# Post-norm attention and expert layer: features per half, first-norm statistics per row tile, transposes in pairs of tiles

## The chip, the cores and the metric

The kernel runs on one core of a Trainium2 chip. The time is device microseconds of that core from start to end of one execution; the median of several executions counts. Engines are called TensorE (PE in the rows), VectorE (DVE), ScalarE (ACT), GpSimd (POOL) and SyncE (SP, which only issues transfers here).

## What is computed

The input is 4 batches of 512 tokens with 256 features. The first half is attention with 16 heads of 16, mixed by a gate with a linear attention; the second half is an expert layer (8 experts, two per token, plus a shared one). Both end in a residual and a norm.

```python
q = x @ Wq.T ; k = x @ Wk.T ; v = x @ Wv.T           # then rotary positions on q, k
k_feat = elu(k) + 1 ; q_feat = elu(q) + 1
memory = einsum('bhsd,bhse->bhde', k_feat, v)
mem_out = (q_feat @ memory) / (q_feat @ k_feat.sum)  # linear attention
attn = softmax(q k^T * scale) v
x = layernorm(x + (g * mem_out + (1 - g) * attn) @ Wo.T)
w, idx = top_k(softmax(x @ gate_weight.T), 2)        # normed to sum 1
y = sum_k w_k * expert[idx_k](x) + shared(x)         # silu(x wg) * (x wu) @ wd
x = layernorm(x + y)
```

## The kernel before

**Units and queues.** Everything runs in an order written out by hand. A loop goes over 16 groups (4 batches of 4 groups of 4 heads), each with 16 units (4 tiles of 128 rows by 4 heads). In unit u TensorE multiplies a 128 x 512 tile of scores into one of the banks, and VectorE takes its row maxima (L1712). 33 units later TensorE multiplies the same scores again with the maxima taken off (L956), ScalarE takes the exponential (L1172), and every fourth unit TensorE multiplies four heads with the values (L823). From unit 33 on the first kind of score has three banks, so its product for unit n waits until the maximum of unit n - 3 is taken.

**Stages.** Between the units each engine runs named stages. Tables give each stage an iteration and a unit (`PROJECT` for batches 2 and 3, L96; `PROJECT_SECOND` and `PROJECT_FIRST` for batches 1 and 0; `FINISH`, `FINISH_THIRD`, `LAST_FINISH` for the end of a batch, L109 to L111; `WEIGHTS`, L118, for the weights' split into two halves of a number). All engines walk the same timetable, and each runs its own part of a stage after its work for that unit. Every engine executes in order, so what stands ahead in its queue holds up what follows. TensorE issues the scores of two units together, at even units. Stages that write one of two shared banks take turns: a turn opens when the one two before it was taken. Those named in `HALVED`, if last in their unit, are done by TensorE in two parts, one per unit, and read a unit later; `xt1`, `k1`, `kt1`, `ct1` are read a unit later too.

**Around the change.** The features elu + 1 of q and k are built from an exponential and a relu on ScalarE (`exp_q.0`, `relu_q.0` and so on, per half of 512 columns) and one VectorE operation for both halves, `feature` (L491 to L495, stages `feat_q`, `feat_k`). `kt0`, `kt1` transpose k's features, `memory` and `mem0` to `mem3` are the linear attention. At the end of a batch `ct0`, `ct1` transpose the attention's output, `wo0`, `wo1` project two row tiles each (L750). On VectorE a `wo` adds the residual (L1366), takes bn_stats of its two tiles (L1369) and their aggregates (L1372), and only then counts the bank as taken. `ln_guess` (L1666 to L1668) makes the first guess of 1/sqrt for four tiles, `ln_apply` on GpSimd does three Newton steps (L1261 to L1264) and norms the four row tiles (L1270); the semaphore `normed_attn` goes up once after the fourth. SP stores the rows, and `xt0`, `xt1` on TensorE (L757) transpose two tiles each after that semaphore. VectorE copies them (L1377), ScalarE and GpSimd split them (`x_high0`, `x_high1`, L1111 and L1289), `logits` (L776) gives the router's input.

**Other names.** `maxt` transposes the maxima; VectorE negates them (L1353), GpSimd splits them (L1279, L1280), SP writes them into the score operand. `low_q`, `low_k` are splits on GpSimd (L501). `xs_high`, `xs_low` split the next inputs (L1094, L1283); the first waits for `v1` of the batch before. `w_high` (ScalarE, L1124) and `w_low` (VectorE, L1679) split the experts' weights. `pos` and what follows it is routing of batches 0 to 2 (round 0). After the loop 46 expert tiles run step by step (`t_xt`, `t_gu` L868, `t_ht` L881, `t_y` L893), with shared products (L788) and their 16 down products (`DOWN_AT`, L839) between; GpSimd gathers rows (L1205) and scatters results (L1212). At the end VectorE combines (L1614) and takes the second norm's statistics (L1621, L1622), which is one row tile at a time.

Of the kernel before, what the change touches and what calls it, by code (L numbers as in the profile page):

```python
# [104 lines left out]
PROJECT_FIRST = {'feat_q': (3, 1), 'low_q.1': (3, 0), 'low_k.1': (3, 13), 'exp_k': (3, 4), 'relu_k': (4, 8), 'feat_k': (4, 9), 'kt0': (4, 12), 'kt1': (4, 13), 'memory': (5, 1), 'mem0': (5, 5), 'mem1': (5, 10), 'mem2': (5, 15), 'mem3': (6, 0)}  # L105
# [177 lines left out]
def build_block(nc, y_pairs, x, xT, wqT, wkT, wvT, woT, gate, cos, sin, blockmask, ident, gwT, route, counting,  # L283
# [8 lines left out]
    with ExitStack() as ctx:  # L292
# [3 lines left out]
        def sem(name):  # L296
            return ctx.enter_context(nc.semaphore(name))
# [1472 lines left out]
```

## Time and profile before

| | before |
|---|---|
| median of 3 runs | 494.76 us (493.95 to 496.36) |
| the profiled execution | 494.26 us, of which the span of instructions is 492.4 us |
| TensorE busy | 432.5 us (88%) |
| VectorE busy | 370.5 us (75%) |
| ScalarE busy | 301.8 us (61%) |
| GpSimd busy | 212.6 us (43%) |
| mean granted clock of TensorE | 0.944 of full |
| bytes moved | 38.05 MB |

All times in rows are microseconds from the start of the span unless marked ns. The loop lies between about 24 and 316 us, the expert tiles between 337 and 474 us. Matmul durations are of pipelined instructions and overlap. Register, branch and transfer-issuing instructions are not counted as busy. The granted clock is given as a share: 1.00 is 2.4 GHz, 0.50 is 1.2 GHz.

### The profile page before, as it was taken

The numbers are of one execution on the slowest core, as the hardware profiler recorded it, in microseconds if no ns is written. First come the engines' busy times: TensorE is split into PE (matmuls) and PEld (weight loads), VectorE is DVE, ScalarE is ACT, GpSimd is POOL, SyncE is SP. The second block draws the span as 40 slices with busy tenths as digits, with TensorE's granted clock in tenths as the row PEclk, the third lists the DMA queues.
The fourth block names the chain that finished last, engine by engine and source line by source line (L and its number), as shares of the span: only waits on it lengthen the run. The fifth ranks groups of instructions, "written<-read, shape, count | busy, mean of one in ns | idle before, by whom it ended". The sixth has DMA issues, their size and how long they took to land.

```text
span 492.4 us, 9017 instructions
## 1 busy us (share of the span) xinstructions
PE 432.5 (88%) x2716; PEld 218.8 (44%) x2716; DVE 370.5 (75%) x888; ACT 301.8 (61%) x613; POOL 212.6 (43%) x254
## 2 busy tenths in 40 slices
PE   8699889999989999789977888899999999999920
PEld 3434222432423443334412342356777687776710
DVE  2689869687787777888799958977655787447985
ACT  1433678577758578756786638755356555565561
POOL 7027801277064466161120331062577666774032
PEclk9969789999989999999899969999999999999975
DMA  6246010101112400101103131021032222327746
GB/s 203 64 135 223 6 61 1 64 10 54 55 41 65 162 2 13 43 13 47 62 1 120 38 81 43 2 66 37 29 117 77 85 78 78 105 79 178 226 127 198
DMA packets 29521, 38.05 MB, mean 77 GB/s; under 512 B 5671, under 2 KB 24843, under 8 KB 29387
## 3 DMA queue, kind: packets, MB, share of 16 engines
q1 hardware_dynamic: 25155, 27.05, 17.4%
q0 software_dynamic: 4080, 10.23, 7.6%
q8 instruction: 24, 0.39, 0.3%
q10 hardware_dynamic: 240, 0.20, 0.2%
q14 instruction: 22, 0.18, 0.1%
HBM read 21.72 MB, written 10.22 MB: 65 GB/s over the span
## 4 chain that ended last, share of the span: by engine, by line
PE 60%; DVE 20%; issue 5%; POOL 5%; ACT 4%; DMA 4%; SPq 1%; ACTq 0%; POOLq 0%; DVEq 0%
PE bank L823 8%; PE bank L939 7%; PE bank L868 6%; PE bank L788 5%; PE bank L956 4%; DVE mx L1712 4%; PE bank L893 4%; PE bank L659 3%; PE bank L750 3%; PE bank L654 2%; PE bank L839 2%; ACT probs_w L1172 2%; PE bank L729 2%; PE bank L776 2%; PE bank L722 2%
## 5 line engine op out<-in xcount | busy, mean ns | idle before, releaser
L1712 DVE TENSOR_REDUCE mx<-bank 128x1 f32<-128x512 f32 x256 | 162.7, 680 | 23.8 <-PE bank L939 23.2
L1172 ACT ACTIVATE probs_w<-bank 128x512 f32<-128x512 f32 x256 | 141.4, 599 | 45.3 <-PE bank L956 44.6
L939 PE MATMUL bank<-stack 48*128 48x512 f16 x256 | 85.0, 407 | 19.1 <-DVE mx L1712 14.9
L956 PE MATMUL bank<-stack 50*128 50x512 f16 x256 | 88.1, 403 | 9.0 <-ACT probs_w L1172 8.5
L823 PE MATMUL bank<-probs_w,v_sb 128*32 128x512 f32 x512 | 73.2, 646 | 0.7 <-ACT probs_w L1172 0.7
L939 PEld LDWEIGHTS bank<-stack 48*128 48x128 f16 x256 | 17.8, 95 | 88.1 <-DVE mx L1712 58.9
L868 PE MATMUL bank<-work,stack 128*128 x276 | 48.9, 313 | 2.5 <-issue 1.3
L1041 ACT ACTIVATE stack<-bank 128x176 f32<-128x176 f32 x46 | 14.6, 317 | 42.4 <-PE bank L868 42.3
L1212 POOL DMA_INDIRECT y_pairs<-stack,pair_sb x31 | 31.3, 1011 | 19.5 <-ACT stack L1059 11.5
L893 PE MATMUL bank<-probs_w,stack 88*128 x276 | 37.8, 272 | 0.8 <-ACT stack L1059 0.8
L1245 POOL TENSOR_TENSOR work<-work,cs_sb 128x1024 f32<-128x1024 f32 x12 | 28.0, 2354 | 24.3 <-ACT work L1004 24.2
L956 PEld LDWEIGHTS bank<-stack 50*128 50x128 f16 x256 | 19.7, 94 | 42.0 <-ACT probs_w L1172 37.2
L1256 POOL TENSOR_TENSOR c_tok<-c_tok,mem_tok 128x256 f32<-128x256 f32 x16 | 11.7, 729 | 55.8 <-DVE c_tok L1362 55.7
L1279 POOL CAST mpart<-mneg 16x128 f16<-16x128 f32 x16 | 5.7, 354 | 65.5 <-DVE mneg L1353 65.5
L868 PEld LDWEIGHTS bank<-work,stack 128*128 128x128 f16 x276 | 25.7, 97 | 18.2 <-issue 7.2
L1059 ACT ACTIVATE stack<-bank,zero_sb,share_sb 128x256 f32<-128x256 f32 x46 | 25.9, 564 | 11.4 <-PE bank L893 11.2
L788 PE MATMUL bank<-xT_sb,work 128*128 128x512 f16 (+1 forms) x144 | 32.6, 379 | 0.0
L1598 DVE SCALAR_TENSOR_TENSOR stack<-bank,stack 128x176 f32<-128x176 f32 x46 | 15.4, 335 | 21.9 <-ACT stack L1041 20.4
L893 PEld LDWEIGHTS bank<-probs_w,stack 88*128 88x128 f16 x276 | 26.4, 97 | 4.4 <-issue 1.1
L501 POOL TENSOR_TENSOR work<-work 128x1024 f16<-128x1024 f32 (+1 forms) x8 | 15.3, 1923 | 20.0 <-ACT work L1150 20.0
L788 PEld LDWEIGHTS bank<-xT_sb,work 128*128 128x128 f16 (+1 forms) x144 | 15.0, 106 | 14.9 <-issue 0.8
L1150 ACT ACTIVATE work<-work 128x512 f16<-128x512 f32 x16 | 9.8, 628 | 18.6 <-DVE work L1320 13.0
(204 smaller groups left out, 787.2 us busy)
## 6 DMA issues: line engine op xcount, KB each, us to landing
stack<-work SPq DMA_DIRECT2D x93, 64.0 KB, 2.6
stack<-wguT SPq DMA_DIRECT2D x5, 704.0 KB, 4.4
v_sb<-y_pairs SPq DMA_DIRECT2D x12, 256.0 KB, 4.4
xT_sb<-xT SPq DMA_DIRECT2D x4, 512.0 KB, 6.6
x_sb<-x SPq DMA_DIRECT2D x1, 2048.0 KB, 8.5
x_rows<-x_sb SPq DMA_DIRECT2D x4, 512.0 KB, 3.5
out<-x_sb SPq DMA_DIRECT2D x16, 128.0 KB, 2.7
y_rows<-stack SPq DMA_DIRECT2D x15, 128.0 KB, 2.3
```

Of the source, the lines that this page charges most:

```text
L788: ins = nc.tensor.matmul(dst[0:R, :], ws_sb[:, jw, o:o + R], xpair[b][:, jx, c, :], start=(c == 0 and p == 0), stop=(c == HC - 1 and p == 2))
L823: ins = nc.tensor.matmul(ps_o[32 * h:32 * h + 32, :], v_sb[:, b % 2, t, (G % GB) * HG + h, :], probs[:, (HG * m + h) % 8, :], start=(t == ...
L868: ins = nc.tensor.matmul(gu_bank(j)[:, 0:GU], xg[j % 2][:, jx, c, :], wr_sb[c][:, jw, bass.ds(expert[j] * GU, GU)], start=(c == 0 and p == ...
L893: ins = nc.tensor.matmul(ps_y, ht[j % 2][0:FH, jh, k, :], wd_sb[0:FH, jw, bass.ds(expert[j] * (2 * H) + k * H, H)], start=(k == 0 and p == ...
L939: nc.tensor.matmul(banks[max_bank(n)][:, :], qk[r0:r0 + KS, 0, i % RING, h // ROW_GROUPS, t * P:(t + 1) * P], qk[r0:r0 + KS, 1, i % RING, ...
L956: nc.tensor.matmul(banks[bank][:, :], qk[r0:r1, 1, j % RING, h // ROW_GROUPS, t * P:(t + 1) * P], qk[r0:r1, 0, j % RING, h // ROW_GROUPS, ...
L1059: nc.scalar.activation(y_sb[j % YRING], ps_y, ACT.Identity, scale=share_sb[:, j:j + 1], bias=zero_sb[:, 0:1]).then_inc(yt_taken, 1)
L1172: nc.scalar.activation(probs[:, n % 8, :], banks[score_bank(n)][:, :], ACT.Exp, scale=SCALE)\
L1212: nc.gpsimd.indirect_dma_start(y_pairs, bass.IndirectOffsetOnAxis(ap=pair_sb[:, j:j + 1], axis=0), y_sb[j % YRING], None, bounds_check=2 * ...
L1245: ins = nc.gpsimd.tensor_tensor(prod[:, 2 * n:2 * n + 2, :], rot[w], cs_sb[:, n, :].unsqueeze(1).broadcast_to([P, HC, S]), ALU.mult)
L1598: nc.vector.scalar_tensor_tensor(out=h_tok[j % 2], in0=gu_bank(j)[:, F:GU], scalar=1.0 / WSCALE, in1=g_tok[j % 2], op0=ALU.mult, op1=ALU.m ...
L1712: nc.vector.tensor_reduce(mx[:, i % 2, max_column(h, t):max_column(h, t) + 1], banks[max_bank(n)][:, :], AX_X, ALU.max)\
```

## The change

The two feature operations of each batch become four, one per half of 512 columns, each with a place of its own; the semaphore that counts them counts halves. On VectorE `wo0` and `wo1` only add the residual and give the bank back. The statistics become four stages `rows0` to `rows3`, one bn_stats and one aggregate per row tile, placed behind `wo1` in batches 0 and 1, and two before and two behind it in batches 2 and 3; `ln_guess` waits for all four by a new semaphore. GpSimd counts `normed_attn` up after each of its four row tiles; `xt0` waits for two of them, `xt1` for four, the store on SP for four. Several dozen places in the tables move, most by one to four units. The tables below are cut to the entries that differ.

```diff
--- before.py
+++ after.py
@@ tables of PROJECT (batches 2 and 3), changed entries only
-'relu_q.1': (2, 9), 'feat_q': (2, 10), 'relu_k.0': (2, 12), 'relu_k.1': (3, 3), 'feat_k': (3, 3), 'v1': (3, 11)
+'relu_q.1': (2, 11), 'feat_q.0': (2, 10), 'feat_q.1': (2, 11), 'relu_k.0': (2, 14), 'relu_k.1': (3, 1), 'feat_k.0': (3, 3), 'feat_k.1': (3, 4), 'v1': (3, 9)
@@ PROJECT_SECOND (batch 1), changed entries only
-'split1_q.1': (2, 11), 'k0': (2, 5), 'split1_k.1': (3, 6), 'feat_q': (3, 9), 'low_k': (3, 12), 'feat_k': (4, 4), 'mem2': (6, 7)
+'split1_q.1': (2, 12), 'k0': (2, 6), 'split1_k.1': (3, 10), 'feat_q.0': (3, 9), 'feat_q.1': (3, 10), 'low_k': (3, 13), 'feat_k.0': (4, 2), 'feat_k.1': (4, 5), 'mem2': (6, 4)
@@ PROJECT_FIRST (batch 0), changed entries only
-'feat_q': (3, 1), 'low_q.1': (3, 0), 'low_k.1': (3, 13), 'feat_k': (4, 9)
+'feat_q.0': (3, 2), 'feat_q.1': (3, 2), 'low_q.1': (3, 2), 'low_k.1': (4, 3), 'feat_k.0': (4, 6), 'feat_k.1': (4, 10)
@@ FINISH (batches 0 and 1), FINISH_THIRD (batch 2), LAST_FINISH (batch 3), changed entries only
-FINISH 'wo0': (1, 0), 'wo1': (1, 0), 'xt1': (2, 0), 'x_high1': (3, 1)
+FINISH 'wo0': (0, 15), 'rows0': (1, 1), 'rows1': (1, 1), 'wo1': (1, 0), 'rows2': (1, 1), 'rows3': (1, 2), 'xt1': (2, 4), 'x_high1': (3, 2)
-FINISH_THIRD 'ct1': (0, 15), 'ln_guess': (1, 3)
+FINISH_THIRD 'ct1': (0, 11), 'rows0': (1, 1), 'rows1': (1, 1), 'rows2': (1, 2), 'rows3': (1, 3), 'ln_guess': (1, 4)
-LAST_FINISH 2: ('wo0',), 3: ('wo1', 'ln_guess', 'ln_apply')
+LAST_FINISH 2: ('wo0', 'rows0', 'rows1'), 3: ('wo1', 'rows2', 'rows3', 'ln_guess', 'ln_apply')
@@ WEIGHTS, PROJECTION_WEIGHTS, ROUTING, LAST_ROUTING, DOWN_AT, changed entries only
-('w_high', 0): ((13, 7), ...), ('w_high', 1): ((13, 8),), ('w_low', 1): ((14, 1),), ('w_high', 2): ((13, 13), ...), ('w_low', 2): ((14, 3), (14, 6)), ('w_high', 3): (..., (14, 3)), ('w_low', 5): ((15, 7), (15, 10))
+('w_high', 0): ((13, 4), ...), ('w_high', 1): ((13, 11),), ('w_low', 1): ((14, 2),), ('w_high', 2): ((13, 12), ...), ('w_low', 2): ((14, 2), (14, 2)), ('w_high', 3): (..., (14, 4)), ('w_low', 5): ((15, 6), (15, 11))
-('pw_high', 0): (0, 7), ('pw_low', 0): (0, 7), ('pw_high', 1): (0, 13), ('pw_low', 1): (2, 7)
+('pw_high', 0): (0, 8), ('pw_low', 0): (0, 6), ('pw_high', 1): (0, 11), ('pw_low', 1): (2, 11)
-('shares', 0): (16, 5), ('pos', 0): (16, 9), ('slots', 0): (17, 4), ('lo_hot1', 0): (17, 6), LAST_ROUTING 13: ('shares',)
+('shares', 0): (16, 4), ('pos', 0): (16, 11), ('slots', 0): (17, 2), ('lo_hot1', 0): (17, 7), LAST_ROUTING 14: ('shares',)
-DOWN_AT = {0: (2, 3, 4, 5), ..., 3: (24, 32, 36, 43)}
+DOWN_AT = {0: (3, 4, 5, 6), ..., 3: (24, 29, 38, 44)}
@@ feature
-            eng.wait_ge(elu_parts, HC * (2 * b + w + 1))
-            nc_eng.scalar_tensor_tensor(out=feat[w], in0=exp_r, scalar=1.0, in1=feat[w], op0=ALU.min, op1=ALU.add)\
+            w, cs, done = split_step(of, b)
+            eng.wait_ge(elu_parts, HC * (b + w) + done)
+            nc_eng.scalar_tensor_tensor(out=feat[w][:, cs, :], in0=exp_r[:, cs, :], scalar=1.0, in1=feat[w][:, cs, :], op0=ALU.min, op1=ALU.add)\
                 .then_inc(feat_ready, 1)
@@ store_rows on SP
-                sp.wait_ge(normed_attn, b + 1)
+                sp.wait_ge(normed_attn, TILES * (b + 1))
@@ kt on TensorE (mem, the load of the last weights and exp on ScalarE count feat_ready in halves in the same way)
-                    pe.wait_ge(feat_ready, 2 * b + 2)
+                    pe.wait_ge(feat_ready, HC * (2 * b + 2))
@@ xt on TensorE
-                    pe.wait_ge(normed_attn, b + 1)
+                    pe.wait_ge(normed_attn, TILES * b + 2 * (n + 1))
@@ ln_apply on GpSimd
-                        ins = nc.gpsimd.tensor_scalar(row, row, std[:, 1, t:t + 1], std[:, 2, t:t + 1], ALU.mult, ALU.add)
-                    ins.then_inc(normed_attn, 1)
+                        nc.gpsimd.tensor_scalar(row, row, std[:, 1, t:t + 1], std[:, 2, t:t + 1], ALU.mult, ALU.add)\
+                            .then_inc(normed_attn, 1)
@@ wo on VectorE
-                    link(nc.vector.tensor_tensor(x_sb[:, n0:n0 + 2, :], g[:, :].rearrange("p (t h) -> p t h", t=2),
-                                                 x_sb[:, n0:n0 + 2, :], ALU.add))
-                    for t in range(2):
-                        ins = nc.vector.bn_stats(stats[:, 2 * n + t, :], x_sb[:, n0 + t, :])
-                    link(ins)
-                    for t in range(2):
-                        ins = nc.vector.bn_aggr(mv[:, b * TILES + 2 * n + t, :], stats[:, 2 * n + t, :])
+                    ins = nc.vector.tensor_tensor(x_sb[:, n0:n0 + 2, :], g[:, :].rearrange("p (t h) -> p t h", t=2),
+                                                  x_sb[:, n0:n0 + 2, :], ALU.add)
@@ stage on VectorE
+                if kind[:-1] == "rows":
+                    t = int(kind[-1])
+                    dve.wait_ge(taken_v, nth((f"wo{t // 2}", b)))
+                    link(nc.vector.bn_stats(stats[:, t, :], x_sb[:, b * TILES + t, :]))
+                    nc.vector.bn_aggr(mv[:, b * TILES + t, :], stats[:, t, :]).then_inc(averaged, 1)
                 if name == "ln_guess":
-                    dve.wait_ge(taken_v, nth(("wo1", b)))
+                    dve.wait_ge(averaged, TILES * (b + 1))
```

## Rows read from the trace of the kernel before

**Rows 1.** the chain that ended last, share by engine (page, part 4)

```profile
PE 60%; DVE 20%; issue 5%; POOL 5%; ACT 4%; DMA 4%; SPq 1%; ACTq 0%; POOLq 0%; DVEq 0%
```

**Rows 2.** windows: length, busy PE PEld DVE ACT POOL (count), clock, DMA share, GB/s

```profile
94.00:111.50 17.50, 17.21 (x113) 6.12 (x106) 13.42 (x32) 12.68 (x24) 10.07 (x8) 1.00 0.15 40
...
251.50:269.00 17.50, 13.35 (x83) 3.67 (x77) 17.01 (x29) 13.14 (x24) 2.62 (x3) 1.00 0.25 85
...
345.00:420.00 75.00, 74.19 (x575) 57.24 (x574) 50.30 (x179) 41.08 (x105) 50.18 (x63) 1.00 0.26 77
```

**Rows 3.** timeline of VectorE, batch 1's finish: start, duration, engine, line, operation

```profile
203.21 0.69 DVE L1366 TENSOR_TENSOR x_sb<-bank,x_sb 128x512 f32<-128x512 f32 x1 [1.29 <-PE bank L750]
...
205.67 0.69 DVE L1366 TENSOR_TENSOR x_sb<-bank,x_sb 128x512 f32<-128x512 f32 x1
...
208.12 1.20 DVE L494 SCALAR_TENSOR_TENSOR linear<-linear 128x1024 f32<-128x1024 f32 x1
...
210.46 1.27 DVE L1666 TENSOR_SCALAR std<-mv 128x4 f32<-128x4 f32 x1
```

**Rows 4.** timeline of GpSimd, the same stretch

```profile
208.02 1.59 POOL L1280 TENSOR_TENSOR mpart<-mneg,mpart 16x128 f16<-16x128 f32 x1
...
216.20 2.17 POOL L1270 TENSOR_SCALAR x_sb<-x_sb,std 128x256 f32<-128x256 f32 x4
```

**Rows 5.** timeline of TensorE, the same stretch; in brackets the wait before

```profile
208.25 0.39 PE L939 MATMUL bank<-stack 48*128 48x512 f16 x1 [0.97 <-DVE mx L1712]
...
209.99 0.39 PE L939 MATMUL bank<-stack 48*128 48x512 f16 x1 [1.34 <-DVE mx L1712]
...
212.78 0.39 PE L939 MATMUL bank<-stack 48*128 48x512 f16 x1 [0.50 <-DVE mx L1712]
...
218.52 0.63 PE L757 MATMUL bank<-ident_sb,x_sb 128*128 128x128 f32 x4 [1.09 <-POOL x_sb L1270]
```

**Rows 6.** groups by line: operation, shape, count | busy, mean ns | idle before

```profile
L494 DVE SCALAR_TENSOR_TENSOR feat_q<-linear,feat_q 128x1024 f32<-128x1024 f32 x4 | 4.9, 1216 | 0.0
...
L1672 DVE SCALAR_TENSOR_TENSOR wq_sb<-wk_sb,wq_sb 128x512 f16<-128x512 f32 x1 | 0.7, 670 | 0.0
```

**Rows 7.** timeline of VectorE, the second norm, one row tile

```profile
449.34 0.43 DVE L1621 BATCH_NORM_STATS2 stats<-x_sb 128x6 f32<-128x256 f32 x1
...
449.90 0.32 DVE L1598 SCALAR_TENSOR_TENSOR stack<-bank,stack 128x176 f32<-128x176 f32 x1
```

**Rows 8.** timeline of ScalarE, batch 0's finish

```profile
148.36 0.63 ACT L1094 ACTIVATE xT_sb<-xT_sb 128x512 f16<-128x512 f32 x1 [2.46 <-issue]
```

**Rows 9.** timeline of TensorE behind it

```profile
149.53 0.39 PE L956 MATMUL bank<-stack 50*128 50x512 f16 x1 [0.26 <-ACT probs_w L1172]
```

**Rows 10.** timeline of VectorE, batch 2's finish

```profile
272.56 0.69 DVE L1366 TENSOR_TENSOR x_sb<-bank,x_sb 128x512 f32<-128x512 f32 x1 [0.59 <-PE bank L750]
```

**Rows 11.** timeline of TensorE, transposes and logits of batches 2 and 3

```profile
285.56 1.06 PE L757 MATMUL bank<-ident_sb,x_sb 128*128 128x128 f32 x8 [2.22 <-POOL x_sb L1270]
...
289.75 3.58 PE L776 MATMUL bank<-gw_sb,xt 128*128 128x8 f32 x16
...
357.73 0.63 PE L757 MATMUL bank<-ident_sb,x_sb 128*128 128x128 f32 x4 [0.25 <-POOL x_sb L1270]
...
369.10 1.85 PE L776 MATMUL bank<-gw_sb,xt 128*128 128x8 f32 x16
```

**Rows 12.** windows, batch 2's finish

```profile
288.00:292.00 4.00, 4.00 (x21) 2.35 (x13) 0.91 (x2) 1.74 (x4) 0.47 (x1) 0.50 0.32 66
```

**Rows 13.** timeline of TensorE, value products at either clock

```profile
57.61 1.93 PE L823 MATMUL bank<-probs_w,v_sb 128*32 128x512 f32 x8
...
61.82 1.93 PE L823 MATMUL bank<-probs_w,v_sb 128*32 128x512 f32 x8
...
85.01 1.06 PE L823 MATMUL bank<-probs_w,v_sb 128*32 128x512 f32 x8
...
88.09 1.06 PE L823 MATMUL bank<-probs_w,v_sb 128*32 128x512 f32 x8
```

More of the change, by code:

```diff
@@ L104 @@
 )
-PROJECT_FIRST = {'feat_q': (3, 1), 'low_q.1': (3, 0), 'low_k.1': (3, 13), 'exp_k': (3, 4), 'relu_k': (4, 8), 'feat_k': (4, 9), 'kt0': (4, 12), 'kt1': (4, 13), 'memory': (5, 1), 'mem0': (5, 5), 'mem1': (5, 10), 'mem2': (5, 15), 'mem3': (6, 0)}
-FINISH = {'ct0': (0, 13), 'ct1': (0, 12), 'wo0': (1, 0), 'wo1': (1, 0), 'ln_guess': (1, 4), 'ln_apply': (1, 7), 'xt0': (1, 12), 'x_high0': (1, 14), 'xt1': (2, 0), 'x_high1': (3, 1), 'logits': (3, 4)}
-FINISH_THIRD = {'ct0': (0, 11), 'ct1': (0, 15), 'wo0': (1, 0), 'wo1': (1, 1), 'ln_guess': (1, 3), 'ln_apply': (1, 7), 'xt0': (1, 12), 'x_high0': (2, 0), 'xt1': (1, 12), 'logits': (2, 0), 'x_high1': (2, 7)}
@@ L111 @@
-LAST_FINISH = {-2: ('ot',), 0: ('ct0',), 1: ('ct1',), 2: ('wo0',), 3: ('wo1', 'ln_guess', 'ln_apply'), 5: ('xt0',), 6: ('xt1', 'x_high0'), 8: ('x_high1',), 9: ('logits',)}
+PROJECT_FIRST = {'feat_q.0': (3, 2), 'feat_q.1': (3, 2), 'low_q.1': (3, 2), 'low_k.1': (4, 3), 'exp_k': (3, 4), 'relu_k': (4, 8), 'feat_k.0': (4, 6), 'feat_k.1': (4, 10), 'kt0': (4, 12), 'kt1': (4, 13), 'memory': (5, 1), 'mem0': (5, 5), 'mem1': (5, 10), 'mem2': (5, 15), 'mem3': (6, 0)}
+FINISH = {'ct0': (0, 13), 'ct1': (0, 12), 'wo0': (0, 15), 'rows0': (1, 1), 'rows1': (1, 1), 'wo1': (1, 0), 'rows2': (1, 1), 'rows3': (1, 2), 'ln_guess': (1, 4), 'ln_apply': (1, 7), 'xt0': (1, 12), 'x_high0': (1, 14), 'xt1': (2, 4), 'x_high1': (3, 2), 'logits': (3, 4)}
@@ L114 @@
+FINISH_THIRD = {'ct0': (0, 11), 'ct1': (0, 11), 'wo0': (1, 0), 'rows0': (1, 1), 'rows1': (1, 1), 'wo1': (1, 1), 'rows2': (1, 2), 'rows3': (1, 3), 'ln_guess': (1, 4), 'ln_apply': (1, 7), 'xt0': (1, 12), 'x_high0': (2, 0), 'xt1': (1, 12), 'logits': (2, 0), 'x_high1': (2, 7)}
+LAST_FINISH = {-2: ('ot',), 0: ('ct0',), 1: ('ct1',), 2: ('wo0', 'rows0', 'rows1'), 3: ('wo1', 'rows2', 'rows3', 'ln_guess', 'ln_apply'), 5: ('xt0',), 6: ('xt1', 'x_high0'), 8: ('x_high1',), 9: ('logits',)}
 MAXT = (1, 2)
 GROUP = {'o_out': (1, 2), 'ot': (1, 7)}
-WEIGHTS = {('w_high', 0): ((13, 7), (13, 8)), ('w_low', 0): ((13, 10), (13, 13)), ('w_high', 1): ((13, 8),), ('w_low', 1): ((14, 1),), ('w_high', 2): ((13, 13), (13, 13)), ('w_low', 2): ((14, 3), (14, 6)), ('w_high', 3): ((13, 13), (14, 3)), ('w_low', 3): ((14, 7), (14, 8)), ('w_high', 4): ((14, 11), (14, 15)), ('w_low', 4): ((14, 13), (15, 1)), ('w_high', 5): ((15, 6), (15, 7)), ('w_low', 5): ((15, 7), (15, 10))}
+WEIGHTS = {('w_high', 0): ((13, 4), (13, 8)), ('w_low', 0): ((13, 10), (13, 13)), ('w_high', 1): ((13, 11),), ('w_low', 1): ((14, 2),), ('w_high', 2): ((13, 12), (13, 13)), ('w_low', 2): ((14, 2), (14, 2)), ('w_high', 3): ((13, 13), (14, 4)), ('w_low', 3): ((14, 7), (14, 8)), ('w_high', 4): ((14, 11), (14, 15)), ('w_low', 4): ((14, 13), (15, 1)), ('w_high', 5): ((15, 6), (15, 7)), ('w_low', 5): ((15, 6), (15, 11))}
@@ L1648, in stage @@
                 if kind == "feat":
[L1649 removed]
+                    feature(dve, nc.vector, of, b)
                 if name == "gate":
```

23 lines of the change are left out of this document (11 added, 12 removed).

## The prediction

> **What bounds the kernel now.** I read the chain that ended last first [rows 1]: TensorE holds 60% of it, VectorE 20%. An average like that hides stages, so next came the table by stretches of 17.5 us [rows 2]. Around 94 us TensorE is busy 17.2 of 17.5 us and VectorE 13.4: TensorE sets the pace. Around 251 us it is the other way round, VectorE 17.0 and TensorE 13.4. After the loop, 345 to 420 us, TensorE is busy 74.2 of 75. So an edit on VectorE is worth something only where VectorE is last, and an edit on a TensorE wait only where nobody else has to catch up behind it. Third I read the timelines of VectorE, TensorE, GpSimd and ScalarE side by side around each finish (output projection, first norm, transposes); this is where the diff acts. The finish of batch 1 is quoted; batch 0 repeats it 70.1 us earlier almost to the nanosecond.
>
> **The finish of batch 1 now.** VectorE [rows 3] adds wo0 at 203.21, then two bn_stats (0.75) and two aggregates, and is at its next maximum 1.68 us later. That maximum ends near 205.5, just when wo1 is ready (add at 205.67). So the statistics of the first two tiles now fill a time in which VectorE would wait for TensorE. Then come wo1 with its statistics, the maxima's minus, one maximum, feat_k in one piece (1.20 us at 208.12), and ln_guess at 210.46, whose first instruction takes 1.27 us. On GpSimd [rows 4] the split of the maxima takes 1.59 us beside feat_k, low_k runs until 211.7, and the four rows are normed from 216.20 to 218.37. TensorE [rows 5] waits 0.97, 1.34 and 0.50 us for maxima, and 1.09 us for the four normed rows before the transposes at 218.52.
>
> **Part by part.** *Features in halves.* 1024 columns take 1216 ns, 512 take 0.67 us in the same kind of operation [rows 6]: two halves cost 0.13 us more, 1.1 us over the eight features. Before the first maximum that is on the path (+0.1). In the loop the halves let one maximum through between them. TensorE's wait near 197.7 us would start its first score 0.6 us earlier, but the second one, issued right behind, waits for the maximum after the second half, at the same time as now: no gain. The rest lies in TensorE-bound stretches: 0, or +1.0 if VectorE were last everywhere.
>
> *Statistics per row tile.* The second norm shows one tile alone: bn_stats at 449.34, the operation behind its aggregate at 449.90, 0.56 us [rows 7]. Four are 2.24, against twice 0.95 now, +0.34 per batch. More important is the order: after wo0's add VectorE goes straight to the maximum (done near 204.9) and then waits 0.8 us for wo1, with nothing queued ahead of it. Behind it are three row stages (1.68), minus, maximum, half, fourth row (0.56), maximum, half. Counting from 205.67: next maximum done at 208.7, second at 210.4, feature at 211.0, third at 211.6; now they end near 208.1, 209.9, 209.3 and 210.5. TensorE's waits ending at 208.25 and 209.99 move by 0.6. But low_k on GpSimd is done by then: the mpart split meets only a half feature, low_k ends near 211.2, and ln_guess takes 0.45 us in place of 1.6. Its end stays at 212.1, and so does TensorE's wait that ends at 212.78. I take +0.2 each for batches 0 and 1; the bounds are 0 and +1.0 (the whole later feature).
>
> The 1.59 us is what the Trainium skill, "SBUF — State Buffer", section on the engine ports, describes: a VectorE operation with two SBUF inputs holds a shared port pair against a GpSimd operation that reads SBUF. The trace agrees (0.42 us is the median of that instruction). By it the halves release GpSimd sooner, which is in the sum already.
>
> *Transposes after two tiles.* The first two rows are done at 217.3, 1.1 us before the fourth. TensorE arrives at 217.4: batch 1 gains the whole 1.09. Batch 0 waits hardly at all there: -0.1. ln_apply itself, its place in GpSimd's queue and the store of the rows on SP (still after four) are unchanged. xt1 four units later and x_high1 one later only trade places with kt1 and a maxt on TensorE, ScalarE and GpSimd; their work is the same and logits waits for neither: 0.
>
> *v1 two units earlier.* In batch 0's finish ScalarE stands 2.46 us before casting the next inputs [rows 8]: xs_high.0 waits for v1's second half, with exponentials queued behind it. TensorE then waits 0.26 us [rows 9] and, a pair of units on, 0.37 us for exponentials. v1 at unit 121 is through before unit 123: -0.6. Lower bound 0, upper -1.4 (VectorE's idle behind it).
>
> *Batch 2.* Here VectorE is last. From wo0's add at 272.56 [rows 10] the new order sums to 0.62 + 1.12 + 0.62 + 0.2 + 0.6 + 0.56 + 0.6 + 0.56 + 0.6 + 0.46 = 5.9 us to the end of ln_guess, 278.5 in place of 277.9. Norm and rows follow on GpSimd, so the fourth row comes at 286.0 in place of 285.4. But both transposes start together at 285.56 now and take 1.06 [rows 11]; then only the second is left, 0.5. Net +0.1. ct1 four units earlier takes 0.5 us of TensorE out from before wo0, but two w_low pieces now stand ahead of a minus (1.7 us, of which GpSimd gets 1.2 back as its cast no longer runs beside them), so SP issues the next weights 0.5 later and ScalarE stands that much longer: 0 together, bounds -0.5 and +0.8. The other moved weight pieces change order in a queue, not its sum.
>
> *Routing and after the loop.* pos two units later: ready some 0.1 us after VectorE asks. Batch 3: moving the first down product out of step 2 lets wo1 and the norm come 1 us earlier and rows release in pairs, so the 0.25 us before its transposes [rows 11] and the 0.3 us gap behind them go: -0.5. *The tail:* the scatter of the last tile of round 0 is issued at 441.85, 3.9 us after its data; GpSimd, with 1.28 us per issue, is last there, so down 13 three steps earlier costs 0. Down 14 moves from ahead of the combine steps to between them, where VectorE is last: +0.4.
>
> **Sum:** +0.1 +0.4 -1.2 -0.6 +0.1 +0.1 -0.5 +0.4 = -1.2 us. Against the profiled execution (494.26, 1.9 around the span) that is 493.1; this execution lies 0.5 below the median of 494.76, inside the spread of the three.
>
> **Rivals.** *A, the clock holds in batch 2's finish.* From 285 to 297 us the granted clock is at 1.2 GHz [rows 12], after TensorE stood 2.2 us before the transposes. Pairs break that gap in two (1.3 and 0.9). At 2.4 GHz logits would take 1.85 in place of 3.58 and the value product 1.06 in place of 1.93 [rows 11, 13]: 2.6 us on the chain, which goes on through VectorE's routing. 490.5 us. For it: batches 0 and 1 have the same gaps to 0.01 us, and only batch 0 falls to 1.2 GHz behind them, so it hangs on little. Against: the idle sum is the same.
>
> *B, slower: VectorE's later maxima drop the clock.* The point of decision is TensorE's wait for the maxima at 208.25 and 209.99 [rows 5]: each 0.6 longer, in batches 0 and 1. If the clock then falls as after 54 us, a group of four units takes 4.21 us (value products at 57.61 and 61.82) and not 3.08 (85.01 to 88.09) [rows 13]. Three such groups cost 3.4; for batch 0, which has one already, 2.3. 493.1 + 5.7 = 498.8. Against it: batch 1 bears 2.3 us of gaps now without a fall.
>
> *C, operation count decides.* If VectorE were last all along, its extra work would be added whole, 1.1 + 4 x 0.34 = 2.5 us, and the waits that go would come back behind it: 496.8. [rows 2] speak against it for most of the span. The Trainium skill, "VectorE: DVE Perf Modes", rules for kernel authors, says as much: minimize the number of operations; the trace agrees with the price, 0.13 us for a second half.
>
> *D, the change hardly bites:* TensorE comes to xt0 when all four rows are done, and ScalarE's wait shifts to another stage. Without the -1.2 and -0.6 and with half of the tail: 494.7.
>
> **How the numbers follow.** Forecast 0.33 (its own range 491.9 to 494.9: the bounds above, added as if independent), A 0.26, B 0.16, C 0.11, D 0.14. A measurement of this kernel tells about 0.5% from no change, that is below 492.3 or above 497.2. Faster: A and a fifth of the forecast, 0.32. Slower: B and a third of C, 0.20. Same: 0.48. The range 490.0 to 497.8 takes in A, C, D and leaves out most of B and a little of A.
>
> **What would show it.** Right: TensorE's wait before the transposes of batch 1 gone; ln_guess's first instruction in batches 0 and 1 at some 0.15 to 0.3 us; ScalarE's 2.46 us before xs_high gone; VectorE idle some 0.8 us before wo1; the row stages 0.56 us apart. Wrong: the chain moving onto the row stages, a new stretch at 1.2 GHz after 137 or 207 us (B), or full clock from 285 us on (A). What would break the forecast as a whole is a shift of phase between the engines in the loop that I can't follow, since every position from unit 3 on starts from a time 0.1 us off.

## The result, and the profile after

The changed kernel is slower. Its median is 499.28 us over 16 executions, against 494.12 us over 16 of the kernel before; the ratio is 1.0111, 95% interval 1.0084 to 1.0138. Medians here are over all executions, while ratios leave out those more than 1.5% above the fastest of their kernel, which were 3 of these 16, and below 5 of the 12 of after_both. The forecast was 493.1 us with a range of 490.0 to 497.8. The result lies outside it, near the 498.8 us of rival B.

The profiled execution of the changed kernel took 496.76 us (span 494.9 against 492.4). It is one of the faster of its 16: they reach from 495.45 us at a mean granted clock of 0.934 to 506.81 at 0.912. The trace therefore shows 2.5 us of a difference that is 5.2 us in the medians.

First the page's row of the chain that ended last, and the windows that answer to [rows 2], shifted by 0, 3.8 and 3.6 us, the delay reached at each to within 0.6 us:

```profile
PE 64%; DVE 18%; ACT 6%; issue 4%; DMA 4%; POOL 3%; ACTq 0%; POOLq 0%; DVEq 0%; SPq 0%
```

```profile
94.00:111.50 17.50, 17.29 (x110) 6.03 (x102) 13.39 (x32) 12.17 (x23) 9.54 (x8) 1.00 0.14 34
255.30:272.80 17.50, 14.00 (x85) 3.87 (x77) 16.95 (x29) 12.44 (x24) 1.42 (x3) 0.90 0.24 85
348.60:423.60 75.00, 74.69 (x582) 58.03 (x581) 50.85 (x179) 41.35 (x107) 51.18 (x64) 1.00 0.26 79
```

TensorE holds 64% of the chain, up from 60%. In the first and third stretch the busy time of TensorE and VectorE is within about 1% of before. In the second TensorE is busy 14.00 us in place of 13.35, at a clock of 0.90 in place of 1.00, but VectorE, at 16.95 as before, sets the pace there. So I looked for the place: the table gives the start of VectorE's maximum of a given unit, after minus before, from the timelines of L1713 and L1712, and then the last exponential and the span.

| unit 112 | 124 | 140 | 176 | 188 | 192 | 252 | last exponential | span |
|---|---|---|---|---|---|---|---|---|
| +0.61 | +3.22 | +1.48 | +1.56 | +5.41 | +3.86 | +3.78 | +3.55 | +2.5 us |

Units 112 to 140 are the finish of batch 0, units 176 to 192 that of batch 1. Each loses first (2.61 and 3.85 us) and gets back behind it (1.74 and 1.55). Every other step is 1.0 us or less. VectorE in the finish of batch 1, where [rows 3] stand for before; start, duration, engine, line, operation, and in brackets the wait before:

```profile
204.68 0.69 DVE L1367 TENSOR_TENSOR x_sb<-bank,x_sb 128x512 f32<-128x512 f32 x1 [1.21 <-PE bank L751]
205.87 0.69 DVE L1713 TENSOR_REDUCE mx<-bank 128x1 f32<-128x512 f32 x1 [0.49 <-PE bank L940]
207.15 0.69 DVE L1367 TENSOR_TENSOR x_sb<-bank,x_sb 128x512 f32<-128x512 f32 x1 [0.59 <-PE bank L751]
207.75 0.42 DVE L1661 BATCH_NORM_STATS2 stats<-x_sb 128x6 f32<-128x256 f32 x1
...
208.31 0.39 DVE L1661 BATCH_NORM_STATS2 stats<-x_sb 128x6 f32<-128x256 f32 x1
...
209.55 0.67 DVE L1713 TENSOR_REDUCE mx<-bank 128x1 f32<-128x512 f32 x1
210.15 0.67 DVE L495 SCALAR_TENSOR_TENSOR linear<-linear 128x512 f32<-128x512 f32 x1
...
211.86 1.87 DVE L495 SCALAR_TENSOR_TENSOR linear<-linear 128x512 f32<-128x512 f32 x1
213.65 0.68 DVE L1713 TENSOR_REDUCE mx<-bank 128x1 f32<-128x512 f32 x1
214.25 0.15 DVE L1667 TENSOR_SCALAR std<-mv 128x4 f32<-128x4 f32 x1
```

The two halves of feat_k are the same operation on the same shape, but one takes 0.67 us and the other 1.87. GpSimd [rows 4] and TensorE [rows 5] in the same stretch:

```profile
210.04 1.06 POOL L1281 TENSOR_TENSOR mpart<-mneg,mpart 16x128 f16<-16x128 f32 x1
211.07 2.11 POOL L502 TENSOR_TENSOR work<-work 128x1024 f16<-128x1024 f32 x1
```

```profile
210.27 0.39 PE L940 MATMUL bank<-stack 48*128 48x512 f16 x1 [1.52 <-DVE mx L1713]
...
212.00 0.60 PE L940 MATMUL bank<-stack 48*128 48x512 f16 x1 [1.34 <-DVE mx L1713]
...
213.88 1.09 PE L714 MATMUL bank<-ident_sb,linear 128*128 128x128 f32 x4 [1.26 <-DVE linear L495]
214.89 1.94 PE L824 MATMUL bank<-probs_w,v_sb 128*32 128x512 f32 x8
...
222.04 0.66 PE L758 MATMUL bank<-ident_sb,x_sb 128*128 128x128 f32 x4
```

low_k (L502) starts 0.8 us before the second half and ends at 213.18; the half then ends 0.55 us later. TensorE's kt0 (L714) waits 1.26 us for that half. Before, TensorE stood for 0.97, 1.34 and, later, 0.50 us, 2.8 us in all; now it stands for 1.52, 1.34 and 1.26, 4.1 us in all. Behind the second wait each matmul runs slower: the value product takes 1.94 us. Before it took:

```profile
210.90 1.07 PE L823 MATMUL bank<-probs_w,v_sb 128*32 128x512 f32 x8
```

Windows of 4 us, the third figure from the right being the granted clock; first after, then before:

```profile
208.00:212.00 4.00, 1.15 (x10) 0.21 (x7) 3.86 (x13) 2.68 (x5) 2.24 (x3) 0.92 0.00 0
212.00:216.00 4.00, 2.73 (x14) 1.02 (x14) 3.93 (x7) 1.00 (x2) 1.98 (x5) 0.50 0.10 33
216.00:220.00 4.00, 4.00 (x25) 1.70 (x22) 2.04 (x6) 1.54 (x4) 3.12 (x13) 0.72 0.03 8
```

```profile
212.00:216.00 4.00, 3.50 (x26) 1.37 (x24) 3.97 (x9) 2.37 (x5) 2.70 (x14) 1.00 0.13 41
```

The wait of 1.09 us before the transposes is gone (L758 has no bracket above), but not by the release in pairs. GpSimd has normed all four rows by 221.05, and TensorE comes to the transposes 1.0 us later, at 222.04; in batch 0 it comes 0.8 us after the fourth row.

```profile
218.87 2.18 POOL L1271 TENSOR_SCALAR x_sb<-x_sb,std 128x256 f32<-128x256 f32 x4
```

So the late TensorE takes back part of its delay by itself, since the kernel before waits at this place. The kernels halves and rows below show how much: their transposes still wait for four rows, and between units 188 and 192 each gets back 0.69 us. At most 0.86 of the 1.55 us in batch 1 is due to the pairs and v1. In batch 0 halves and rows get nothing back, and the 1.74 us are due to them.

ScalarE's 2.46 us [rows 8] is gone too (halves still has 2.20 us of it, rows 2.46):

```profile
150.20 0.63 ACT L1095 ACTIVATE xT_sb<-xT_sb 128x512 f16<-128x512 f32 x1
```

### The profile page after: what moved, and what is told of

It is laid out like the page before. It is cut to its first block, busy times and chain, and to the rows that moved or that the text cites. A ratio compares the mean times of both kernels' runs of the same rounds, so it can differ in the third digit from the quotient of the medians.

```text
span 494.9 us, 9026 instructions
## 1 busy us (share of the span) xinstructions
PE 434.3 (88%) x2716; PEld 218.7 (44%) x2716; DVE 372.5 (75%) x896; ACT 301.9 (61%) x613; POOL 211.2 (43%) x254
## 4 chain that ended last, share of the span: by engine, by line
PE 64%; DVE 18%; ACT 6%; issue 4%; DMA 4%; POOL 3%; ACTq 0%; POOLq 0%; DVEq 0%; SPq 0%
PE bank L824 10%; PE bank L940 7%; PE bank L869 6%; PE bank L957 5%; DVE mx L1713 5%; PE bank L789 5%; PE bank L894 4%; PE bank L660 3%; ACT probs_w L1173 3%; PE bank L751 3%; PE bank L840 3%; PE bank L655 2%; PE bank L730 2%; PE bank L723 2%; DVE x_sb L1610 2%
## 5 line engine op out<-in xcount | busy, mean ns | idle before, releaser
L1713 DVE TENSOR_REDUCE mx<-bank 128x1 f32<-128x512 f32 x256 | 163.6, 682 | 28.6 <-PE bank L940 28.4
L940 PE MATMUL bank<-stack 48*128 48x512 f16 x256 | 87.1, 416 | 20.7 <-DVE mx L1713 16.2
L957 PE MATMUL bank<-stack 50*128 50x512 f16 x256 | 90.2, 413 | 8.2 <-ACT probs_w L1173 7.9
L824 PE MATMUL bank<-probs_w,v_sb 128*32 128x512 f32 x512 | 75.5, 664 | 0.7 <-ACT probs_w L1173 0.7
L1280 POOL CAST mpart<-mneg 16x128 f16<-16x128 f32 x16 | 4.5, 279 | 70.7 <-DVE mneg L1354 70.7
L502 POOL TENSOR_TENSOR work<-work 128x1024 f16<-128x1024 f32 (+1 forms) x8 | 15.4, 1926 | 23.3 <-ACT work L1151 23.3
L1206 POOL DMA_INDIRECT wq_sb<-x_rows,idx_sb x16 | 16.9, 1056 | 11.0 <-PE bank L852 6.7
```

The source lines that it names most:

```text
L824: ins = nc.tensor.matmul(ps_o[32 * h:32 * h + 32, :], v_sb[:, b % 2, t, (G % GB) * HG + h, :], probs[:, (HG * m + h) % 8, :], start=(t == ...
L940: nc.tensor.matmul(banks[max_bank(n)][:, :], qk[r0:r0 + KS, 0, i % RING, h // ROW_GROUPS, t * P:(t + 1) * P], qk[r0:r0 + KS, 1, i % RING, ...
L957: nc.tensor.matmul(banks[bank][:, :], qk[r0:r1, 1, j % RING, h // ROW_GROUPS, t * P:(t + 1) * P], qk[r0:r1, 0, j % RING, h // ROW_GROUPS, ...
L1206: nc.gpsimd.indirect_dma_start(x_ring[j % XRING], None, x_rows[0:(ROUNDS[r][-1] + 1) * S, :], bass.IndirectOffsetOnAxis(ap=idx_sb[:, j:j + ...
L1713: nc.vector.tensor_reduce(mx[:, i % 2, max_column(h, t):max_column(h, t) + 1], banks[max_bank(n)][:, :], AX_X, ALU.max)\
```

## The experiments

Two theories stood against each other. **Collision:** low_k on GpSimd holds up the second half of feat_k, and kt0 with it. **Order:** the row statistics now stand behind wo1, ahead of the maxima for which TensorE waits. In both, a fall of TensorE's clock may add to the wait. The kernels were timed in three groups of four (halves to places, halves_low_k to pairs_v1_low_k, after_low_k to no_rows_low_k), each group on another chip with the kernel before beside it, so across groups the ratios are compared and not the microseconds. Ratios are to the kernel before, with the 95% interval; the last two columns are what a finish costs net in the profiled execution (start of the maximum of unit 140 less that of unit 112, and 192 less 176, each against before).

| run | ratio | finish 0 | finish 1 |
|---|---|---|---|
| changed kernel | 1.0111 (1.0084 to 1.0138) | +0.87 | +2.30 |
| halves | 1.0147 (1.0085 to 1.0209) | +1.95 | +2.07 |
| rows | 1.0151 (1.0094 to 1.0209) | +0.96 | +1.43 |
| pairs_v1 | 0.9974 (0.9942 to 1.0005) | -1.28 | -0.20 |
| places | 1.0010 (0.9968 to 1.0053) | 0.00 | +0.01 |
| halves_low_k | 0.9992 (0.9947 to 1.0037) | -0.27 | -1.14 |
| halves_busy_pe | 1.0080 (1.0036 to 1.0124) | +1.94 | +0.69 |
| rows_early | 1.0029 (0.9983 to 1.0075) | +0.12 | +0.25 |
| pairs_v1_low_k | 0.9962 (0.9921 to 1.0003) | -1.31 | +1.20 |
| after_low_k | 0.9995 (0.9963 to 1.0027) | -0.49 | +0.64 |
| after_rows_early | 1.0090 (1.0052 to 1.0127) | +0.27 | +2.29 |
| after_both | 0.9897 (0.9857 to 0.9937) | -0.28 | -0.19 |
| no_rows_low_k | 0.9898 (0.9851 to 0.9944) | -3.11 | -0.44 |

### The change taken apart: four kernels that together make it

**halves** is before with the two-part features and their places alone (of its tables one entry is shown).

```diff
-'feat_k': (3, 3)
+'feat_k.0': (3, 3), 'feat_k.1': (3, 4)
```

> The kernel before with the features in halves alone (their places in the tables as in the changed kernel; statistics, release of the transposes, v1 and all other places as before). Collision theory (the second half of feat_k runs beside low_k on GpSimd and kt0 on TensorE waits for it): the second half takes about 1.9 us, kt0 is late by 1 us or more in batches 0 and 1, 1.0 to 3 us slower than before, most of it if TensorE's clock falls there. Order theory (the row statistics ahead of the maxima are the cause): within 0.5 us of before, since the halves are harmless alone. The prediction's own term: +0.1.

Measured: 500.71 us median, ratio 1.0147. In the finish of batch 1:

```profile
210.04 0.67 DVE L495 SCALAR_TENSOR_TENSOR linear<-linear 128x512 f32<-128x512 f32 x1
210.64 0.67 DVE L1713 TENSOR_REDUCE mx<-bank 128x1 f32<-128x512 f32 x1
211.24 2.39 DVE L495 SCALAR_TENSOR_TENSOR linear<-linear 128x512 f32<-128x512 f32 x1
```

```profile
210.97 2.11 POOL L502 TENSOR_TENSOR work<-work 128x1024 f16<-128x1024 f32 x1
```

```profile
213.78 1.08 PE L714 MATMUL bank<-ident_sb,linear 128*128 128x128 f32 x4 [1.87 <-DVE linear L495]
```

low_k begins 0.27 us before the second half, so the half stands for nearly all of low_k, 2.39 us. The order theory foresaw no loss here and fails as the only cause. The loss of 6.2 us in the medians is larger than the 3.0 us the collision theory allowed. Of the 7.0 us by which the profiled span is longer, the two finishes give 4.0; another 3.1 come behind the last exponential, which neither theory explains.

**rows** is before with the statistics as stages of their own, in the changed kernel's places (shown for batches 0 and 1).

```diff
-'wo0': (1, 0), 'wo1': (1, 0)
+'wo0': (0, 15), 'rows0': (1, 1), 'rows1': (1, 1), 'wo1': (1, 0), 'rows2': (1, 1), 'rows3': (1, 2)
```

> The kernel before with the statistics per row tile as own stages alone. Order theory: the maxima behind wo1 come 0.6 us later, TensorE's waits before them grow to about 1.6 and 1.9 us, the clock falls to 1.2 GHz behind them in batch 1: 2 to 6 us slower. Collision theory: feat_k stays in one piece, low_k starts behind it, the clock holds: 0.2 to 1 us slower. The prediction's own term: +0.5.

Measured: 500.37 us, ratio 1.0151. TensorE's two waits grew by 0.56 and 0.53 us, as the order theory said, and feat_k was not blocked (1.20 us):

```profile
208.10 0.39 PE L939 MATMUL bank<-stack 48*128 48x512 f16 x1 [1.53 <-DVE mx L1712]
...
210.36 0.42 PE L939 MATMUL bank<-stack 48*128 48x512 f16 x1 [1.87 <-DVE mx L1712]
...
211.76 1.94 PE L823 MATMUL bank<-probs_w,v_sb 128*32 128x512 f32 x8
```

By the ratios of halves and rows there are two causes, and each alone costs at least as much as the whole change. The profiled execution of rows, 4.7 us below its median, shows only the 2.4 us of the two finishes, after a lead of 1.7 us before them.

**pairs_v1** is before with the transposes released in pairs, xt1 and x_high1 moved, and v1 two units earlier.

```diff
-pe.wait_ge(normed_attn, b + 1)
+pe.wait_ge(normed_attn, TILES * b + 2 * (n + 1))
-'v1': (3, 11)
+'v1': (3, 9)
```

> The kernel before with the transposes released after two normed tiles, xt1 and x_high1 in the changed kernel's places, and v1 two units earlier; nothing else. All theories: 1.0 to 1.8 us faster (the wait of 1.09 us before batch 1's transposes and ScalarE's 2.46 us before the next inputs' cast both go). If waits come back behind it: 0 to 0.5 us faster.

Measured: 492.45 us, ratio 0.9974; as a time that can't be told from no change. In the trace the steps back are the same as in the changed kernel: 1.74 us from unit 124 to 140, 1.55 from 188 to 192. TensorE reaches the transposes 0.25 us (batch 0) and 0.39 us (batch 1) before the fourth row is normed, so the pairs save no more than that there. In batch 1 the gain was eaten beforehand: TensorE's waits are 0.97 and 1.34 us to the hundredth as before, but the window from 204 to 208 us has a granted clock of 0.78, the next 0.79.

**places** is before with the remaining moved entries (weights, routing, down products, mem2, ct1; of these the down products are shown).

```diff
-DOWN_AT = {0: (2, 3, 4, 5), ..., 3: (24, 32, 36, 43)}
+DOWN_AT = {0: (3, 4, 5, 6), ..., 3: (24, 29, 38, 44)}
```

> The kernel before with only the remaining moved places: the weights' splits, the routing of round 0 and of the last batch, the down products, mem2 of batch 1 and ct1 of batch 2. Collision and order theories: within 0.8 us of before (the prediction's terms +0.1, 0 and +0.4 for the tail). Rival that the many moved places are the cause: 2 to 5 us slower.

Measured: 493.70 us, ratio 1.0010. The rival that the many moved entries are the cause falls.

### Each suspected cause taken away by itself

**halves_low_k** moves low_k off feat_k.1, into a time in which GpSimd stands 12 us; split1_k.1, on which it waits, goes where ScalarE stands.

```diff
-'split1_k.1': (3, 4), 'low_k': (3, 6)
+'split1_k.1': (3, 0), 'low_k': (3, 1)
```

> halves with low_k taken off the second half of feat_k: split1_k.1 on ScalarE four units earlier, low_k on GpSimd five units earlier, ahead of the maxima's split, in a time in which GpSimd stands 12 us. Collision theory: the second half of feat_k falls from 2.39 to about 0.67 us, TensorE's wait of 1.87 us before kt0 goes to 0.1 or less, the clock holds behind it in batch 1: 3 to 6 us faster than halves, at or below before (492 to 495). Order theory (a maximum between the halves delays kt0, whoever blocks): within 1.5 us of halves, about 499.

Measured: 493.58 us, ratio 0.9992; 1.5% below halves.

```profile
200.96 2.14 POOL L502 TENSOR_TENSOR work<-work 128x1024 f16<-128x1024 f32 x1 [6.46 <-ACT work L1151]
```

```profile
208.28 0.67 DVE L495 SCALAR_TENSOR_TENSOR linear<-linear 128x512 f32<-128x512 f32 x1
```

```profile
209.09 0.63 PE L714 MATMUL bank<-ident_sb,linear 128*128 128x128 f32 x4 [0.30 <-DVE linear L495]
209.65 1.06 PE L824 MATMUL bank<-probs_w,v_sb 128*32 128x512 f32 x8
```

Same order of features and maxima on VectorE, no blocked half, kt0 waits 0.30 us in place of 1.87, the value product is back at 1.06, and the windows from 204 to 220 us show clock 1.00 (halves had 0.50 from 212 to 216). The collision theory holds. The move is no gain by itself: pairs_v1_low_k, below, has it without a collision to remove and is as fast as pairs_v1.

**halves_busy_pe** leaves the collision in and fills TensorE's wait with products that nobody reads.

```diff
+if b >= 2 and n == 0:
+    for _ in range(11):
+        nc.tensor.matmul(g[:, 0:P], ident_sb[:], ident_sb[:], start=True, stop=True)
 pe.wait_ge(feat_ready, HC * (2 * b + 2))
```

> halves with eleven products of the identity, whose result is overwritten, on TensorE ahead of its wait for feat_k at kt0, in batches 2 and 3 (they fill the 1.87 us in which it stands in the finishes of batches 0 and 1). Collision and clock theory: kt0 comes as late as in halves, but the granted clock stays at 2.4 GHz behind 212 us; the loss falls by the slow share, 2 to 4 us faster than halves. If the clock is no part of the loss: within 0.7 us of halves.

Measured: 498.12 us, ratio 1.0080. That is 0.7% less than halves, but the two intervals overlap, so the times alone don't separate them. The trace of batch 1 does:

```profile
212.64 2.39 DVE L495 SCALAR_TENSOR_TENSOR linear<-linear 128x512 f32<-128x512 f32 x1
```

```profile
213.09 2.72 PE L711 MATMUL bank<-ident_sb 128*128 128x128 f32 x22
215.64 0.60 PE L717 MATMUL bank<-ident_sb,linear 128*128 128x128 f32 x4
216.17 1.06 PE L827 MATMUL bank<-probs_w,v_sb 128*32 128x512 f32 x8
```

```profile
213.00:217.00 4.00, 4.00 (x36) 3.08 (x34) 3.93 (x7) 0.72 (x2) 2.08 (x4) 1.00 0.11 37
```

The half is blocked as long as before, the products even overrun it by some 0.5 us, and still the finish costs 0.69 us in place of 2.07, since the clock stays at 2.4 GHz. So at least 1.4 of 2.07 us in that finish is the clock. In batch 0 nothing was won (1.94 against 1.95): there the clock had fallen before the products began, they took 4.21 us instead of 2.72 and held kt0 until 2.2 us after the half was done, which used up what the faster value product behind them (1.06 us) gave back.

**rows_early** keeps the four stages but puts them back in the order of before (batches 0 and 1).

```diff
-'rows0': (1, 1), 'rows1': (1, 1), 'wo1': (1, 0), 'rows2': (1, 1), 'rows3': (1, 2)
+'rows0': (1, 0), 'rows1': (1, 0), 'wo1': (1, 0), 'rows2': (1, 1), 'rows3': (1, 1)
```

> rows with the statistics back in the order of before in batches 0 and 1: rows0 and rows1 behind wo0 and ahead of the next maximum, rows2 and rows3 directly behind wo1, so that the work is the same and only its place differs. Order theory: waits of 0.97 and 1.34 us on TensorE again give or take 0.15, 3 to 6 us faster than rows, within 1.5 us of before. If the extra operations as such cost it (0.34 us per batch): within 1 us of rows.

Measured: 496.12 us, ratio 1.0029, 1.2% below rows with the same instructions.

```profile
208.13 0.39 PE L939 MATMUL bank<-stack 48*128 48x512 f16 x1 [1.12 <-DVE mx L1712]
...
209.86 0.39 PE L939 MATMUL bank<-stack 48*128 48x512 f16 x1 [1.34 <-DVE mx L1712]
```

The waits are 1.12 and 1.34 us. The place cost the time, not the 0.34 us of work per batch.

**pairs_v1_low_k** adds the move of low_k to pairs_v1, as a faster candidate.

> pairs_v1 with the same move of split1_k.1 and low_k. Collision theory: ln_guess's first instruction falls from 1.27 to 0.15 us and GpSimd's split of the maxima from 1.59 to at most 1.2, TensorE's wait of 0.50 us goes: 0.5 to 2.5 us faster than pairs_v1, the fastest so far. If low_k off there only collides elsewhere: within 0.5 us of pairs_v1.

Measured: 493.46 us, ratio 0.9962, which is pairs_v1 again; the expected gain did not come. ln_guess's first instruction fell from 1.27 to 0.15 us, but TensorE's waits of 0.97 and 1.34 us are for maxima ahead of it and stayed, and in the profiled execution the clock fell behind them:

```profile
208.00:212.00 4.00, 3.73 (x16) 1.15 (x18) 2.41 (x7) 1.08 (x2) 1.89 (x10) 0.50 0.01 2
```

### The same in the changed kernel

**after_low_k** is the changed kernel with split1_k.1 and low_k moved as above.

> The changed kernel with split1_k.1 and low_k moved as in halves_low_k, nothing else. Both causes hold (collision and order each cost): the second half of feat_k is 0.67 instead of 1.87 us and kt0's wait of 1.26 us goes, the waits of 1.52 and 1.34 us for the maxima stay: 2 to 4 us faster than the changed kernel, ratio to before 1.002 to 1.007. If the collision were the whole loss: ratio 0.995 to 0.999. If only the order counts with everything in: ratio 1.009 or more.

Measured: 494.41 us, ratio 0.9995, which lies between the two expectations and a little nearer to that of the collision as the whole loss; its interval (0.9963 to 1.0027) reaches into both. The second half takes 0.68 us, kt0 waits 0.30. TensorE's waits of 1.52 and 1.34 us stay. The order is not free beside it: after_both, below, is 1.0% faster still by the ratios, whose intervals don't overlap, and 2.3 us by the medians.

**after_rows_early** is the changed kernel with rows_early's entries.

> The changed kernel with rows0 and rows1 ahead of the maximum behind wo0 and rows2 and rows3 directly behind wo1 in batches 0 and 1, nothing else. Both causes hold: the maxima come 0.6 us earlier, but low_k still blocks the second half of feat_k (2 us or more) and kt0 waits 1.3 to 1.9 us: 0 to 2 us faster than the changed kernel, ratio 1.006 to 1.011. If the order alone were the loss: ratio 0.995 to 1.001.

Measured: 497.66 us, ratio 1.0090, within the changed kernel's own interval (1.0084 to 1.0138). The two causes partly hide each other:

```profile
209.55 2.38 DVE L495 SCALAR_TENSOR_TENSOR linear<-linear 128x512 f32<-128x512 f32 x1
```

```profile
212.08 1.09 PE L714 MATMUL bank<-ident_sb,linear 128*128 128x128 f32 x4 [2.01 <-DVE linear L495]
```

The fourth row stage stood between the halves. Without it the second half comes earlier and meets low_k from its start: 2.38 us in place of 1.87, and kt0 waits 2.01 in place of 1.26. What the order gives, the collision takes.

**after_both** has both moves.

> The changed kernel with both moves. Both causes hold and nothing else costs: full clock behind the waits of batch 1, the gains of pairs and v1 come through: ratio to before 0.990 to 0.998, 490 to 494 us, as pairs_v1 less the 0.34 us per batch and the halves. If something else in the change costs as much: 1.003 or more.

Measured: 492.11 us over all 12 executions, 0.5% below the 494.65 us of the kernel before beside it; the ratio, over 7 of them, is 0.9897 (0.9857 to 0.9937). It beats both kernels, with all parts of the change in it, by how much is open between 0.5% and 1.0%.

```profile
208.47 0.39 PE L940 MATMUL bank<-stack 48*128 48x512 f16 x1 [1.12 <-ACT probs_w L1173]
...
209.67 0.39 PE L940 MATMUL bank<-stack 48*128 48x512 f16 x1 [0.81 <-DVE mx L1713]
...
210.35 0.63 PE L714 MATMUL bank<-ident_sb,linear 128*128 128x128 f32 x4 [0.30 <-DVE linear L495]
```

Three waits of 2.2 us together, against 4.1 in the changed kernel and 2.8 in before. Both finishes now cost slightly less than before (-0.28 and -0.19), although this execution lay 2.2 us above its median and its clock was 0.88 and 0.69 from 208 to 216 us; "full clock behind the waits of batch 1" is not borne out by it.

**no_rows_low_k** is the changed kernel with low_k moved and the statistics as before.

> The changed kernel with the statistics as before (in wo's own step) and low_k moved: halves, pairs, v1 and all other places in. Collision theory: halves without the collision cost nothing, so this is pairs_v1 or better, ratio 0.990 to 0.997. Ordered against after_both it prices the statistics per tile: within 1.5 us, below it.

Measured: 488.99 us, ratio 0.9898 (0.9851 to 0.9944). The ratio is that of after_both, but the median over all executions is 3.1 us lower (6 against 12 of them). So the statistics per tile gain nothing in the right place; whether they still cost something there these runs don't settle.

## Why the prediction was wrong

**The step that failed** is "low_k on GpSimd is done by then", with what was built on it: that ln_guess ends at 212.1 as before, that TensorE's wait ending at 212.78 stays, and "+0.2 each for batches 0 and 1; the bounds are 0 and +1.0". I moved the maxima and the half feature later and let GpSimd finish low_k earlier, and asked only whom low_k would no longer meet (ln_guess; its first instruction is 0.15 us now, as said). I did not ask whom it would meet instead. By my own times low_k ran from about 209.1 to 211.2 us and the second half from 210.4 to 211.0, right inside it. The loss before the gains was 2.61 us in batch 0 and 3.85 in batch 1, where I had 0.2 each. The sum also had no term for the clock, which in halves makes at least 1.4 of the 2.07 us that batch 1 loses.

All five signs that I had named for being right appeared: the wait before the transposes gone, 0.15 us for ln_guess's first instruction, ScalarE's wait gone, VectorE idle before wo1, the row stages 0.52 to 0.56 us apart. None of them could see the new wait for kt0. The sign for rival B, slow clock after 207 us, appeared as well.

The sentence on the ports had the rule and used it one way only. The Trainium skill, "SBUF — State Buffer", section "SBUF: two separate sides", says that whichever of a VectorE operation with two SBUF inputs and a GpSimd operation that reads SBUF starts first gets the shared pair for its whole length and the other fully blocks. The trace of halves agrees to about 0.1 us: low_k ends at 213.08, the half at 213.63, 0.55 us later, and a half alone takes 0.67. Who is first can't be read from recorded starts that lie close together: in the changed kernel the split of the maxima starts at 210.04 and the first half at 210.15, and yet the split is held (1.06 us in place of 0.42) and the half is not (0.67). "The halves release GpSimd sooner" was true (1.06 us in place of 1.59 for the split), and that is what made low_k start in time to block the second half.

**Rival B** had a chance of 0.16 and came nearest. Its point of decision was right: the two waits for maxima grew by about 0.6 us in rows, and the clock fell. But in the changed kernel only the first grew (0.97 to 1.52; the second stayed at 1.34), and a third wait, for kt0, came in. B's price of 498.8 us has the right size with half of the mechanism missing, and that is luck: it was counted from the profiled execution of before, and the profiled execution of the changed kernel took 496.76 us. My argument against it, that batch 1 bears 2.3 us of gaps without a fall, did not bear weight: pairs_v1 has the same two gaps to the hundredth and fell there.

**Features in halves, +0.1:** the price of an instruction was right (0.67 and 0.67 against 1.20 us; from 670 and 1216 ns it is 0.12 and not 0.13, and 1.0 and not 1.1 over the eight features), the term was not; halves alone costs 6 us in the median. Batch 0's finish lies 70.2 us before batch 1's, not 70.1, and it repeats VectorE's times but not TensorE's: its value product took 1.94 us and that of batch 1 1.07. The upper bound, +1.0 if VectorE were last everywhere, counted only work and no waiting on another engine.

**Statistics per tile, +0.34 per batch and 0.6 later:** stages 0.52 to 0.56 us apart, as said; VectorE waited 0.59 us before wo1 (0.8 said). The order costs more than the 0.2 each: rows lies 1.2% (6 us) above rows_early, of which the traces show 2.0 us in the two finishes.

**Transposes in pairs, -1.2, and v1, -0.6:** together they gave at most 2.6 us (1.74 in batch 0 and 0.86 in batch 1), against 1.8, but not where I had them. I gave the pairs 1.09 us in batch 1; there TensorE came 1.0 us after the fourth row, as it came 0.8 us after it in batch 0, so at the first transposes the pairs saved nothing. In batch 0 I had 0.7 us in all and got 1.74, with ScalarE's 2.46 us gone. Whether v1 or the moved xt1 and x_high1 gave the surplus was not tried.

**Batch 2, +0.1:** -0.1 from unit 192 to 252. **Other places, 0 and +0.1:** 0.6 us had come together before unit 112, in small steps; places alone is even with before. **After the loop, -0.5 +0.4:** the changed kernel makes up 1.0 us between the last exponential and the end, so -0.1 was 0.9 off. The final combine steps themselves shifted by 0.2 us at most against each other.

**Rival A** did not come: from 288 to 304 us the clock was 0.73, 0.84, 0.59 and 0.56 in four windows, 0.68 on average, as from 284 to 300 us before. **C** fails with its mechanism; the same instructions in other places (after_both) give 492.1 us. **D** had its first condition right, TensorE comes to xt0 when all four rows are done, but ScalarE's wait did go, and D's 494.7 us has no room for the losses in the finishes.

**What stays open:** why equal waits of TensorE lose the clock in one execution and not in another. Batch 1 in before and in pairs_v1 is an example; another is no_rows_low_k, with the waits of halves_low_k (0.97, 0.81 and 0.30 us) and a clock of 0.78 from 204 to 208 us where halves_low_k kept 1.00. Of the 5.2 us between the medians the two profiled executions show 2.5. That the rest is the clock too fits the clocks of the single executions, but no trace shows it.

## What to carry to other kernels

Two engines can block each other's instructions. When an edit shifts them against each other, list every pair of their instructions that can block one another, at the new times and in both directions. A collision that leaves one place has usually moved to another, and here it cost most where the bounding engine, TensorE, waited for the instruction that lost.

A step that nobody waits for, like the row statistics, belongs in a wait that exists anyway. Splitting an operation costs little by itself (0.12 us here), but each part can be caught by something the whole was too early for.

When parts of a change don't add up (here 1.5% and 1.5% alone, 1.1% with everything in), take each cause out of the full change as well. Taken out one at a time they gave 1.2% and 0.2%, together 2.1% by the ratios and 1.4% by the medians.

## What was unexpected of the hardware

A wait of TensorE can cost more than its length. Filling a wait of 1.87 us with products that nobody needs took 1.4 us off the finish of batch 1, although kt0 itself was no earlier with respect to the feature; the granted clock stayed at 1.00 where it had been 0.50. This is one profiled execution of either kernel; in batch 0, where the clock had fallen before the products began, they gained nothing.

Single executions spread with the clock: the 16 of the changed kernel go from 495.45 us at 0.934 to 506.81 at 0.912, and those between them follow roughly in the same order (500.03 at 0.923, 501.09 at 0.918, but also 499.44 at 0.931). Which of the two causes the other these numbers don't show.
